# A graph layer's one-hot of nodes, made on ScalarE instead of VectorE

### Which function is being tuned?

```python
h = relu(layernorm(x))
msg = relu(h[src] + edge_attr)
aggr = segment_sum(msg, dst)              # 6,250 rows
y = relu((h + aggr) @ W1 + b1) @ W2 + b2
out = x + h + relu(y)
```

### What was edited?

`relT` holds, for each edge, the position of its node in the group's window. VectorE compared positions 0 to 79 with it in one instruction for all eight tiles, with the positions held in PSUM. Now ScalarE takes |position + (-relT)| tile by tile, with the negated `relT` as the bias of each row, and then relu(1 - that) over all eight tiles at once. It does so for the next group right after the message relu of the present one, and for group 0 after the first square root.

```diff
+            def pick_nodes(g, s, rnd, tiles=EG):
+
+                if not isinstance(rnd, int) or rnd > 0:
+                    act.wait_ge(multiplied[s], rnd)
+                for j in range(tiles):
+                    last = nc.scalar.activation(pick[s][:, j, :], node_id[:, :], ACT.Abs,
+                                                bias=less_rel[:, bass.ds(g, 1), j])
+                last.then_inc(apart[s], 1)
+                act.wait_ge(apart[s], rnd + 1)
+                nc.scalar.activation(pick[s][:, 0:tiles, :], pick[s][:, 0:tiles, :], ACT.Relu, bias=1.0, scale=-1.0
+                                     ).then_inc(picked[s], 1)
+
             def relu(s, rnd):
                 act.wait_ge(summed[s], rnd + 1)
                 nc.scalar.activation(msg[s][:, :], msg[s][:, :], ACT.Relu).then_inc(relu_done[s], 1)
+                last = isinstance(rnd, int) and rnd * NS + s + 1 == NG - 1
+                pick_nodes(rnd * NS + s + 1, (s + 1) % NS, rnd + (s + 1) // NS, RT if last else EG)
...
             std_of_rows(0)
+            act.wait_ge(list_copied, LB)
+            pick_nodes(0, 0, FIRST)
...
-                nc.vector.tensor_copy(relT[:, :, j0:j1],
-                                      tr_ps[k % 2][:, 0:(j1 - j0) * NG].rearrange("p (j g) -> p g j", j=j1 - j0)
-                                      ).then_inc(list_copied, 1)
+                nc.vector.tensor_scalar(less_rel[:, :, j0:j1],
+                                        tr_ps[k % 2][:, 0:(j1 - j0) * NG].rearrange("p (j g) -> p g j", j=j1 - j0),
+                                        -1.0, None, ALU.mult).then_inc(list_copied, 1)
...
-            nc.vector.tensor_copy(node_ps, node_id[:, :]).then_inc(node_ps_ready, 1)
-            dve.wait_ge(node_ps_ready, 1)
...
-                if rnd is not FIRST:
-                    dve.wait_ge(multiplied[s], rnd)
-                nc.vector.tensor_tensor(
-                    pick[s][:, :, :], node_ps.unsqueeze(1).broadcast_to([P, EG, WIN]),
-                    relT[:, bass.ds(g, 1), :].rearrange("p g j -> p (g j)").unsqueeze(2).broadcast_to([P, EG, WIN]),
-                    ALU.is_equal).then_inc(picked[s], 1)
```

More of the change, by code:

```diff
@@ L137, in gnn_kernel @@
         relT = sb("relT", [P, NG, EG])
+        less_rel = sb("less_rel", [P, NG, EG])
         tail_src = sb("tail_src", [TE, 1], I32)
@@ L187, in gnn_kernel @@
         const_ps = ps("const_ps", [P, 512])
-        node_ps = const_ps[:, 0:WIN]
         src_words = const_ps[:, 128:128 + P // 2].bitcast(I32)
@@ L226, in gnn_kernel @@
         picked = sems("picked")
+        apart = sems("apart")
         multiplied = sems("multiplied")
@@ L237, in gnn_kernel @@
         src_ps_ready = sem("src_ps_ready")
-        node_ps_ready = sem("node_ps_ready")
         chosen = [sem(f"chosen{b}") for b in range(2)]
```

### What did one profiled run look like?

The page is one execution under the profiler, slowest core; times in us unless marked ns, Lnnn a source line. Parts: engine busy times, 40 slices in busy tenths (PEclk is TensorE's granted clock), DMA queues, the critical chain, the costliest instruction groups (busy, mean ns, idle before and its releaser), DMA issues.

```text
span 982.8 us, 18159 instructions
## 1 busy us (share of the span) xinstructions
PE 802.7 (82%) x6525; PEld 651.8 (66%) x6525; DVE 678.5 (69%) x998; ACT 132.7 (14%) x172; POOL 730.6 (74%) x746
## 2 busy tenths in 40 slices
PE   0053587998898898898899889889889889888984
PEld 0043475776787777677777777677777778777773
DVE  0977767677676777767767767677676776777761
ACT  3333210110111111110110111011110111101111
POOL 5748778777777777777777777777777777777773
PEclk9995697998999999999999999999999999999995
DMA  4634343333433433334334343433343343334321
GB/s 134 180 116 125 91 94 72 94 98 86 108 83 98 99 97 85 97 93 99 83 93 97 91 100 85 100 99 86 89 99 96 96 88 93 99 90 107 81 71 33
DMA packets 94415, 93.92 MB, mean 96 GB/s; under 512 B 47463, under 2 KB 69096, under 8 KB 94143
## 3 DMA queue, kind: packets, MB, share of 16 engines
q1 hardware_dynamic: 70430, 57.12, 21.0%
q0 software_dynamic: 23552, 36.18, 17.7%
q10 hardware_dynamic: 416, 0.43, 0.1%
HBM read 88.84 MB, written 4.81 MB: 95 GB/s over the span
## 4 chain that ended last, share of the span: by engine, by line
POOL 68%; issue 25%; DVE 3%; DMA 3%; PE 1%; POOLq 1%; SPq 0%; ACT 0%; DVEq 0%
POOL hsrc L410 68%; DMA xm<-x 2%; DVE stats L643 1%; DVE hm L634 0%; DVE hm L632 0%; DMA hsrc<-h_rows,idx 0%; POOLq L433 0%; DMA idx<-src 0%; SPq L283 0%; PE tr_ps L1008 0%; SPq L285 0%; PE tr_ps L943 0%; POOLq L93 0%; DVE e_stats L696 0%; PE win_ps L960 0%
## 5 line engine op out<-in xcount | busy, mean ns | idle before, releaser
L410 POOL DMA_INDIRECT hsrc<-h_rows,idx x703 | 694.1, 987 | 223.4 <-issue 214.1
L989 PE MATMUL row_ps<-table,choose 128*128 128x288 bf16 x4655 | 620.2, 296 | 83.8 <-DVE choose L722 83.5
L989 PEld LDWEIGHTS row_ps<-table,choose 128*128 128x128 bf16 x4655 | 465.1, 101 | 221.8 <-DVE choose L722 83.6
L722 DVE TENSOR_TENSOR choose<-col_ids,const_ps 128x3200 bf16<-128x3200 bf16 (+1 forms) x190 | 333.2, 1785 | 28.9 <-PE row_ps L989 23.1
L762 DVE TENSOR_TENSOR msg<-msg,hsrc 128x768 f32<-128x768 f32 x99 | 95.4, 963 | 185.2 <-DMA hsrc<-h_rows,idx 184.9
L960 PE MATMUL win_ps<-pick,msg 128*96 128x80 f32 x1660 | 165.8, 255 | 37.6 <-ACT msg L499 35.0
L499 ACT ACTIVATE msg<-msg 128x768 f32<-128x768 f32 x103 | 86.8, 843 | 769.4 <-DVE msg L762 761.7
L960 PEld LDWEIGHTS win_ps<-pick,msg 128*96 128x96 f32 x1660 | 160.4, 172 | 45.2 <-issue 38.1
L730 DVE TENSOR_TENSOR pick<-const_ps,relT 128x640 f32<-128x640 f32 x104 | 85.6, 823 | 3.3 <-DVE xt L835 0.3
L420 POOL DMA_INDIRECT hsrc<-x,idx x32 | 34.2, 1068 | 15.1 <-issue 9.5
L739 DVE TENSOR_REDUCE hsrc<-row_ps 128x96 f32<-128x288 f32 x95 | 42.8, 450 | 0.1
(11 more groups left out here) (107 smaller groups left out, 129.9 us busy)
## 6 DMA issues: line engine op xcount, KB each, us to landing
msg<-edge_attr SPq DMA_DIRECT2D x103, 336.0 KB
hsrc<-h_rows,idx POOLq DMA_INDIRECT x703, 2.5
src_all<-src SPq DMA_DIRECT2D x95, 64.0 KB, 3.0
msg<-edge_attr SPq DMA_DIRECT2D x103, 48.0 KB
xm<-x SPq DMA_DIRECT2D x2, 1152.0 KB, 22.5
h_rows<-hm SPq DMA_DIRECT2D x2, 1152.0 KB, 4.8
out<-hm SPq DMA_DIRECT2D x24, 96.0 KB
idx<-src SPq DMA_DIRECT2D x103, 3.5 KB, 1.6
```

The source lines that it names most:

```text
L410: nc.gpsimd.indirect_dma_start(out=hsrc_s[:, j * D:(j + 1) * D], out_offset=None, in_=h_rows, in_offset=bass.IndirectOffsetOnAxis(ap=idx_s ...
L722: nc.vector.tensor_tensor(choose[:, k0:k1, :], col_ids[:, k0:k1, :], src_ps.unsqueeze(1).broadcast_to([P, k1 - k0, P]), ALU.is_equal).then ...
L989: last = nc.tensor.matmul(row_ps[s % 2][:, 0:PARTS * D], choose[:, k, :], table[:, k, :, :].rearrange("p c d -> p (c d)"), start=(k == 0), ...
```

### How fast was the old version?

| what | value |
|---|---|
| median of three runs | 979.52 us (978.7 to 985.65) |
| the profiled execution's own time | 984.62 us |
| its span | 982.8 us |
| mean granted TensorE clock | 0.931 |
| busy: TensorE | 802.7 us (82%) |
| busy: VectorE | 678.5 us (69%) |
| busy: ScalarE | 132.7 us (14%) |
| busy: GpSimd | 730.6 us (74%) |
| chain that ended last | GpSimd 68%, issue 25%, VectorE 3%, DMA 3% |

### Did it help?

Faster: a run takes 0.56% less time than it did.

| | before | after |
|---|---|---|
| median of 15 runs each | 982.63 us | 976.72 us |
| the profiled execution's own time | 984.62 us | 975.29 us |
| its span | 982.8 us | 973.4 us |

The changed kernel is faster: ratio 0.9944, 95% interval 0.9931 to 0.9957, that is 4 to 7 us. The two profiled executions lie on the outer sides of their medians, so the two traces stand 9.4 us apart where the medians stand 5.9 us apart.

The account below looks back on a forecast made before the run. GpSimd, with its 703 gathers, was taken to bound the kernel where the change acts. The loop added zero and the start 3.6 us: 979.5 + 3.6 = 983 us, range 978.5 to 990.

Parts of the forecast that it names:

- GpSimd bounds the loop, and it waits for an index load only at the start: In the loop, seven gathers a group make some 8.75 us; GpSimd's only index-load wait, 9.3 us, comes once at the start.
- the mean of 987 ns: GpSimd's 703 gather instructions: 987 ns each, 0.30 us apart, seven a group making some 8.75 us.
- In the loop neither gain nor cost lies on the path: zero: Loop: VectorE loses 0.82 us a group, ScalarE has 4.4 us of work in a period of 8.75 us; effect zero.
- The start costs 3.6 us: Start: two one-hots of 3.5 us delay group 1's square root, so group 5's gathers begin 3.6 us later, for good.
- The strongest way to the other side: 978.5 us: Start: roots come early enough, or the wait soaks up stretched gathers; only the 1.0 us gained stays, 978.5 us.
- the start's gain of 1.0 us: Start: VectorE loses 0.82 us and a 0.22 us copy before group 0's add, so GpSimd starts 1.0 us sooner.
- a wait that soaks up stretched gathers: Start: the wait absorbs gathers stretched by VectorE's adds, several taking 1.3 to 3.4 us instead of 0.95.
- The forecast's 0.35 us: ScalarE's one-hot: eight activations of 128x80 should take about 2.8 us, judged from six of 128x96 in 2.24 us.

### Why was the prediction wrong?

The forecast was 983 us, 3.6 us slower than the median then known (979.52 us, of three runs); measured were 976.72 us against 982.63 us, the medians of 15 runs each, faster by 5.9 us.

**Main cause.** A gather instruction of GpSimd, 0.95 us long, is stretched by up to 0.8 us when it starts while VectorE's message add runs, whose two inputs lie in SBUF. In the loop, from 160 us on, the stretches of gathers came to 11.4 us before and 2.7 us after the change, and since GpSimd's gathers and the 0.30 us between them are 93% of the chain that ended last in the kernel before, those 8.7 us are most of the 9.4 us by which the two traced executions differ; the medians differ by 5.9 us. With VectorE's add in the changed kernel moved 0.8 us later in every loop group, by an unused instruction in PSUM ahead of it, the stretches rose to 34.7 us and the kernel took 1007.8 us; with the add 1.3 us later, about one period of the gathers (1.25 us), they were 13.9 us and the time 988.2 us, so that the longer delay cost less. (One run each.)

The Trainium skill (GPSIMD Engine Reference, Specifications) says that GpSimd's SBUF interfaces are shared with VectorE, with contention for instructions with two SBUF inputs. The trace agrees: the add with both inputs in SBUF stretches gathers (530.65 and 530.73 us: 1.71 us), while the one-hot compares, with one input in PSUM, run over gather after gather of 0.94 to 0.95 us.

**Step by step.**

- *GpSimd bounds the loop, and it waits for an index load only at the start.* Right. But the mean of 987 ns was taken as the cost of a gather. Undisturbed ones took 945 ns; the other 42 ns, 29 us over 703 gathers, were nearly all stretches, and they were up for change.
- *In the loop neither gain nor cost lies on the path: zero.* This is the step that failed. VectorE's 0.82 us did matter, by a roundabout way. In the kernel before, VectorE waited 1.24 us (median) for TensorE's output rows once in a loop iteration and made the next source one-hot late. In the iteration at 514 us TensorE then idled 2.67 us and had a mean granted clock of 0.78, with 49 products in 7.85 instead of 6.18 us; so the window product began 5.2 us after its group's message add instead of 2.0, and the edge load behind it started 0.6 us after the last gather of the next group; that gather's rows landed 1 us later and VectorE's add fell over a gather's start. With the compare gone from VectorE, its wait for the rows was 0.46 us, TensorE's idle time 1.03 us, the clock stayed at 1.00, and the load started 2.5 us before the gather. That one group of four carried 7.6 of the 11.4 us.
- What the runs showed of this: with a VectorE instruction of 0.82 us in PSUM, its result unused, put in the compare's place, 4.8 of the 5.9 us came back (981.5 us), so VectorE's time is what counts, not where the one-hot is made. With the compare kept on VectorE and the finishing of the output rows put one group later, so that VectorE doesn't wait for TensorE's rows, the kernel took 974.9 us, the whole gain. With the edge loads, and a load of 64 KB ahead of each, moved to 0.8 to 1.1 us after the last gather's start, its rows landed 3.0 to 3.1 us after the gather instead of 1.6 to 1.7. The lower clock has its own part: in 3 of 20 iterations of the kernel before, the same idle time of 2.6 us was followed by 49 products in 6.18 us, at a granted clock of 1.00. The load then started some 0.8 us before the last gather and the stretches were 0.12 us in the mean; in the other 17 it started mostly 0.3 to 0.8 us after it, and they were 0.42 us. No run sets the clock alone, so these shares rest on a few iterations of one trace.
- *The start costs 3.6 us.* Right in kind, too large. The one-hot took 2.1 and 0.74 us on ScalarE, not 3.5 in all, the square root behind it moved by 2.8 us and not 4.5, and group 5's gathers began 1.95 us later. By the end of group 11's gathers the changed kernel was 0.6 us behind, since its stretches up to 160 us were 16.0 instead of 17.8 us. With the first four one-hots back on VectorE it took 975.2 us, 1.5 us less, not told apart by the intervals.
- *The strongest way to the other side: 978.5 us.* The forecast had allowed for the start's gain of 1.0 us alone, or for a wait that soaks up stretched gathers. It named the stretched gathers, but only those of the start; the loop had 11.4 us of them. That 978.5 us lies near the 976.7 measured is luck: it stood for 1.0 us less than the median then known, and the change gave 5.9 us.

### What carries over to other kernels?

When a queue of short instructions on one engine is the path, compare the mean of one with the smallest: the difference times the count is what other engines take from it, and the timeline shows which of their instructions lie over its starts. An engine that is off the path can then be worth time by its phase alone, and the sign of a delay depends on where it comes to lie in the period, so ask of a change that frees an engine which transfers and adds it moves, and against what. Here a reordering that spared VectorE one wait in a loop iteration gave about as much (974.9 us) as 82 us of work moved to another engine (976.7 us).

### What did the runs show of the hardware?

- The start of a gather is what is sensitive. An add that starts 0.08 us after a gather's start slowed neither (0.94 and 0.96 us); a gather that starts inside an add takes longer by the rest of the add less 0.12 to 0.13 us, in over 200 cases of the eight traces. When the gather starts less than 0.04 us after the add, it is the add that takes longer, up to 1.03 us instead of 0.96, and the gather keeps its 0.95 us.
- VectorE's sum of 128x4608, both inputs in SBUF, took 4.96 us and had a gather of 4.74 us over it; the same happened after the change.
- Over five of these kernels (all but those with moved loads or adds) the rows of a group's last gather landed 1.65 us after it (median of 262 groups) where the edge load of 336 KB started about 2.5 us before that gather, and 2.75 us after it (25 groups) where it started about 0.5 us behind the gather's start. With a load of 64 KB 0.5 us ahead of it, one that started 0.8 to 1.1 us behind the start had them land after 3.0 to 3.1 us; from 1.5 us behind the start on it was mostly 1.65 us again.
- An activation of 128x80 with a bias per row took 0.26 us in a row of eight (2.11 us), though the page of the profile gives 346 ns as the mean of one: the spans overlap. The forecast's 0.35 us came from six of 128x96 in 2.24 us that also had a scale per row.
